# Softmax denominators from the ones half of the value tile, with their logarithms moved across partitions by DMA

**Profiler page.** One profiled execution on the slowest core, in us unless ns is written; L12 is line 12 of the kernel. 1 busy time (PEld: TensorE's weight loads), 2 busy tenths in 40 slices (PEclk: granted clock), 3 DMA queues, 4 the chain that ended last, 5 costly groups with the idle time before them and its releaser, 6 DMA issues.

```text
span 1285.1 us, 43225 instructions
## 1 busy us (share of the span) xinstructions
PE 1246.9 (97%) x15904; PEld 925.3 (72%) x15905; DVE 997.0 (78%) x2436; ACT 796.7 (62%) x1795; POOL 413.3 (32%) x268
## 2 busy tenths in 40 slices
PE   7999999999999999999999999999999886999998
PEld 5566776777667666776677777777766555999998
DVE  2767888888888888888888888888888866777776
ACT  3366666666666666666666666666666664555555
POOL 0000322232232232232232222222222247666666
PEclk8999999999999999999999999999999988999999
DMA  9432333333333333333333333333330003543332
GB/s 389 159 105 79 92 93 92 93 92 93 92 92 93 92 93 93 92 93 93 93 92 92 93 93 92 93 93 92 93 92 16 15 17 83 139 112 101 105 98 66
DMA packets 95146, 124.80 MB, mean 97 GB/s; under 512 B 56619, under 2 KB 77149, under 8 KB 94592
## 3 DMA queue, kind: packets, MB, share of 16 engines
q1 hardware_dynamic: 38400, 102.47, 25.1%
q0 software_dynamic: 56576, 19.93, 7.4%
HBM read 101.27 MB, written 20.82 MB: 95 GB/s over the span
## 4 chain that ended last, share of the span: by engine, by line
PE 81%; DVE 7%; issue 4%; DVEq 3%; DMA 1%; ACT 1%; POOL 1%; SPq 0%; POOLq 0%; ACTq 0%
PE bank_emb L476 21%; PE bank_s L533 9%; PE bank_x L547 7%; PE bank_y L456 7%; PE bank_s L620 4%; PE bank_s L597 4%; PE bank_z L456 4%; PE bank_y L632 3%; PE bank_y L650 3%; DVEq L1776 3%; DVE home_x L1780 3%; PE bank_z L580 2%; PE bank_s L456 2%; PE bank_s L826 1%; PE bank_y L673 1%
## 5 line engine op out<-in xcount | busy, mean ns | idle before, releaser
L1843 POOL DMA_INDIRECT expert_rows<-row_sb,placei x128 | 282.9, 2210 | 568.8 <-issue 400.7
L476 PE MATMUL bank_emb<-home_x 128*128 128x256 f32 (+1 forms) x1216 | 341.8, 395 | 6.0 <-DMA home_x<-in_x_main 6.0
L476 PEld LDWEIGHTS bank_emb<-home_x 128*128 128x128 f32 (+1 forms) x1216 | 211.7, 191 | 88.7 <-issue 63.1
L1308 DVE TENSOR_TENSOR home_s<-bank_s,con 97x776 f32<-97x776 f32 x256 | 239.5, 957 | 20.2 <-PE bank_s L533 20.0
L1860 POOL DMA_INDIRECT out_tokens<-yo,tok x104 | 120.6, 1160 | 73.2 <-issue 49.1
L1325 DVE TENSOR_REDUCE mx<-bank_s 97x8 f32<-97x776 f32 x128 | 117.8, 962 | 31.4 <-PE bank_s L597 31.3
L1060 ACT ACTIVATE home_s<-bank_s 97x776 f32<-97x776 f32 x128 | 97.6, 815 | 59.5 <-PE bank_s L620 59.3
L533 PE MATMUL bank_s<-qm,xn 32*97 32x452 f32 x1024 | 130.5, 577 | 1.6 <-DVE vp L1315 1.2
L547 PEld LDWEIGHTS bank_x<-home_s,vp 97*32 97x32 f32 x4096 | 89.6, 110 | 33.0 <-issue 29.2
L547 PE MATMUL bank_x<-home_s,vp 97*32 97x97 f32 x4096 | 111.7, 248 | 1.4 <-DVE vp L1315 1.2
L826 PE MATMUL bank_s<-w2e,home_s 128*128 x832 | 110.3, 276 | 0.0
(11 more groups left out here) (291 smaller groups left out, 2359.7 us busy)
## 6 DMA issues: line engine op xcount, KB each, us to landing
home_x<-in_x_main SPq DMA_DIRECT2D x96, 768.0 KB, 4.4
home_x<-expert_rows SPq DMA_DIRECT2D x104, 129.0 KB
w1e<-in_exp_w SPq DMA_DIRECT2D x1, 2576.0 KB, 11.7
txt<-in_txt_t SPq DMA_DIRECT2D x32, 64.0 KB, 3.7
w2e<-in_exp_w SPq DMA_DIRECT2D x1, 2048.0 KB, 16.2
expert_rows<-row_sb,placei POOLq DMA_INDIRECT x128, 8.8
out_tokens<-yo,tok POOLq DMA_INDIRECT x104
home_x<-in_x_tail SPq DMA_DIRECT2D x32, 48.0 KB, 3.2
```

The source lines that it names most:

```text
L476: mm = pe.matmul(banks["emb"][:, 0:NPG], wtok[0:k, c, :], x_sb[0:k, c, :], start=(c == 0), stop=(c == KC - 1))
L1308: ins = dve.tensor_tensor(sm[:, k % 2, 2 * h:2 * h + 2, :], pair(h), decay, ALU.mult)
L1843: pool.indirect_dma_start(out=rows[:, :], out_offset=bass.IndirectOffsetOnAxis(ap=placei[:, k, c:c + 1], axis=0), in_=row_sb[:, k, c, E:E ...
```

**Timings so far.**

| What | Before |
|---|---|
| time, median of 3 runs (lowest to highest) | 1286.33 us (1285.09 to 1290.25) |
| profiled execution: its time; span of its trace | 1287.28 us; 1285.1 us |
| TensorE matmul busy | 1246.9 us (97%) |
| VectorE busy | 997.0 us (78%) |
| ScalarE busy | 796.7 us (62%) |
| GpSimd busy | 413.3 us (32%) |
| mean granted TensorE clock | 0.989 of full speed |

**Reference program.**

```python
h = tok(x)                                  # patches @ W, class token, times pos_embed
h = jnp.concatenate([h, txt], axis=1)       # 128 samples x 97 tokens x 128
h = h + retention(_layernorm(h))            # "A": 8 heads of 16, decay mask, gate
h = h + ffn(_layernorm(h))                  # "B" and "C"

def ffn(x):
    q = (x @ Wq + bq).reshape(b, s, 8, 16)  # k, v alike
    scores = jnp.einsum('bqhd,bkhd->bhqk', q, k) / 4
    attn = jax.nn.softmax(scores, axis=-1)
    o = jnp.einsum('bhqk,bkhd->bqhd', attn, v).reshape(b, s, d) @ Wo + bo
    t = _layernorm(x + o, ln1_g, ln1_b).reshape(b * s, d)
    probs = jax.nn.softmax(t @ gate_W + gate_b, axis=-1)
    idx, gw = jnp.argmax(probs, axis=-1), jnp.max(probs, axis=-1)
    # out: expert idx of 8 (128 -> 512 gelu -> 128) applied to t, times gw
```

**Patch.** Three things change together.

- `b_sums` is gone. `vp2` is filled with ones where it had zeros, and `b_mix` writes the even heads' products to one bank (`B.even`) and the odd heads' to another (`B.odd`), each with `start` and `stop` set. In `B.even` 16 partitions of each 32 hold an even head's output and the other 16 its sums; in `B.odd` it is the other way round.
- ScalarE takes a logarithm from each bank (`b_den_log`, with 0 and 1 for scale and bias on the partitions not wanted), copies the even outputs out (`b_numer_even`), and issues eight transfers per group that move the logarithms by 16 partitions (`b_move`); VectorE merges the odd outputs (`b_numer`); Exp gives the reciprocals, and `b_divide` multiplies in SBUF.
- The order of the steps on TensorE, ScalarE and VectorE, the groups that they serve and the bank table are new, in the loop and behind it. `yo` shares its memory with `qx` and `kx`.

Below, the TensorE order of the loop is whole; of the orders of ScalarE and VectorE only the steps around the change are shown.

```diff
-        qx = sb("qx", [P, 2, N])
-        kx = sb("kx", [P, 2, N])
+        home_q = sb("home_q", [P, 4 * N])
+        qx, kx = view(home_q, 0, 2, N), view(home_q, 2 * N, 2, N)
+        yo = view(home_q, 0, SLOTS, P)
         qx_col = sb("qx_col", [P, 4])
         mark = sb("mark", [P, 4])
         kx_bias = sb("kx_bias", [P, 4])
-        yo = sb("yo", [P, SLOTS, P])
         rden = sb("rden", [P, N])
+        den_log = sb("den_log", [P, 2, N])
+        numer = sb("numer", [P, 2, N])
+        log_moved = sb("log_moved", [P, N])
         o2 = sb("o2", [P, N])
...
-            def b_sums(g, k):
-                ps = use(g, "B.den") if k == 0 else banks[BANK_OF[g, "B.den"]]
+            def b_mix(g, k):
+
+                if k == 0:
+                    read(pe, g, "B.v")
+                    use(g, "B.even")
+                    use(g, "B.odd")
+                ps = (banks[BANK_OF[g, "B.even"]], banks[BANK_OF[g, "B.odd"]])
                 for h in range(2):
                     read(pe, g, f"B.shifted{k}.{h}")
-                for o in range(2):
-                    for r in range(4):
-                        src = pt[:, k, r, :].rearrange("p (c o t) -> p c o t", c=2, o=2)[:, :, o, :]
-                        mm = pe.matmul(ps[32 * r:32 * r + 32, 2 * k * S:(2 * k + 2) * S],
-                                       const("den", S)[:, 32 * o:32 * o + 32], src, start=(o == 0), stop=(o == 1),
-                                       skip_group_check=True)
-                if k == 1:
-                    done(mm, g, "B.den")
-
-            def b_mix(g, k):
-                if k == 0:
-                    read(pe, g, "B.v")
-                for h in range(2):
-                    read(pe, g, f"B.shifted{k}.{h}")
-                ps = use(g, "B.o") if k == 0 else banks[BANK_OF[g, "B.o"]]
                 for c in (2 * k, 2 * k + 1):
                     t = slice(c * S, (c + 1) * S)
                     for o in range(2):
                         j = 2 * (c % 2) + o
                         for r in range(4):
                             v = vp2[:, c, r, :, :].rearrange("p a b -> p (a b)")[:, 32 * o:32 * o + 32]
-                            mm = pe.matmul(ps[32 * r:32 * r + 32, t], v, pt[:, k, r, j * S:(j + 1) * S],
-                                           start=(o == 0), stop=(o == 1), skip_group_check=True)
+                            mm = pe.matmul(ps[o][32 * r:32 * r + 32, t], v, pt[:, k, r, j * S:(j + 1) * S],
+                                           start=True, stop=True, skip_group_check=True)
+                        if c == 3 and o == 0:
+                            done(mm, g, "B.even")
                 if k == 1:
-                    done(mm, g, "B.o")
+                    done(mm, g, "B.odd")

             def b_wo(g):
-                read(pe, g, "B.o")
+                pe.wait_ge(s_o2, g + 1)
                 product(g, "B.wo", woc[:], o2[:])
...
             for i in range(FIRST, STEADY):
+                at(ahead, i, 18, 19)
+                at(b_var, i - 2)
+                at(a_mix, i - 1, 0)
+                at(a_scores, i - 1, 3)
+                at(a_mix, i - 1, 1)
+                at(b_k, i - 2)
+                at(ahead, i + 1, 0, 2)
+                at(b_q, i - 2)
                 at(a_scores, i - 1, 2)
-                at(b_sums, i - 3, 0)
-                at(b_sums, i - 3, 1)
-                at(a_mix, i - 1, 1)
+                at(ahead, i + 1, 2, 3)
+                at(a_gate, i - 1)
+                at(ahead, i + 1, 3, 6)
+                at(b_scores, i - 2, 1, first=True)
+                at(a_mix, i - 1, 2)
+                at(a_mix, i - 1, 3)
+                at(a_center, i)
+                at(ahead, i + 1, 6, 7)
+                at(b_scores, i - 2, 0)
+                at(b_values, i - 2)
+                at(b_wo, i - 3)
+                at(a_yvar, i - 1)
+                at(ahead, i + 1, 7, 8)
+                at(b_max_t, i - 2, 0)
+                at(b_max_t, i - 2, 1)
                 at(c_rank, i - 4)
-                at(ahead, i + 1, 0, 1)
-                at(b_q, i - 2)
-                at(a_scores, i - 1, 3)
-                at(ahead, i + 1, 1, 2)
-                at(a_center, i)
-                at(a_mix, i - 1, 2)
-                at(b_mix, i - 3, 0)
-                at(b_mix, i - 3, 1)
-                at(a_mix, i - 1, 3)
-                at(b_scores, i - 2, 1, first=True)
-                at(ahead, i + 1, 2, 4)
-                at(b_wo, i - 3)
+                at(c_rows, i - 3, 0)
                 at(a_var, i)
-                at(ahead, i + 1, 4, 6)
-                at(b_scores, i - 2, 0)
-                at(a_yvar, i - 1)
-                at(ahead, i + 1, 6, 7)
+                at(ahead, i + 1, 8, 9)
+                at(c_rows, i - 3, 1)
+                at(b_shifted, i - 2, 0)
+                at(ahead, i + 1, 9, 10)
+                at(a_q_real, i)
                 at(a_q_imag, i)
-                at(a_q_real, i)
-                at(b_max_t, i - 2, 1)
-                at(ahead, i + 1, 7, 8)
+                at(b_shifted, i - 2, 1)
+                at(ahead, i + 1, 10, 11)
+                at(a_out, i - 1)
                 at(b_hrows, i - 2)
-                at(c_rows, i - 3, 1)
-                at(b_shifted, i - 2, 1)
-                at(a_out, i - 1)
-                at(b_max_t, i - 2, 0)
-                at(b_values, i - 2)
-                at(ahead, i + 1, 8, 9)
-                at(a_scores, i, 1, first=True)
-                at(c_rows, i - 3, 0)
-                at(ahead, i + 1, 9, 11)
+                at(a_scores, i, 0, first=True)
+                at(b_mix, i - 2, 0)
+                at(b_mix, i - 2, 1)
+                at(ahead, i + 1, 11, 14)
+                at(a_scores, i, 1)
                 at(b_center, i - 1)
-                at(a_gate, i)
-                at(ahead, i + 1, 11, 12)
-                at(a_scores, i, 0)
-                at(ahead, i + 1, 12, 14)
-                at(b_var, i - 1)
                 at(ahead, i + 1, 14, 18)
...
             def b_value_rows(g):
                 ps = full(act, g, "B.v")
+                if g:
+                    full(act, g - 1, "B.odd")
                 drain(act.copy(vp2[:].rearrange("p g q o e -> p (g q o) e")[:, :, 0:DH],
                                ps[0:S, 0:512].rearrange("p (q e) -> p q e", e=DH)), g, "B.v")

@@ -1055,17 +1047,39 @@
                 name = f"B.shifted{k}.{h}"
                 full(act, g, name)
                 if g:
-                    full(act, g - 1, "B.den")
-                    full(act, g - 1, "B.o")
+                    full(act, g - 1, "B.odd")
                 drain(act.activation(pt[:, k, 2 * h:2 * h + 2, :], pair(h), ACT.Exp), g, name)

-            def sums_log(g):
-                ps = full(act, g, "B.den")
-                drain(act.activation(rden[:], ps[:, 0:N], ACT.Ln), g, "B.den")
+            def b_den_log(g, o):
+
+                ps = full(act, g, "B.odd" if o else "B.even")
+                if g:
+                    act.wait_ge(s_moved, 128 * g)
+                act.activation(den_log[:, o, :], ps[:, 0:N], ACT.Ln, bias=const("odd" if o else "even"),
+                               scale=const("even" if o else "odd")).then_inc(s_dlog[o], 1)
+
+            def b_numer_even(g):
+                ps = full(act, g, "B.even")
+                if g:
+                    read(act, g - 1, "B.odd")
+                drain(act.mul(numer[:, 0, :], ps[:, 0:N], const("even")), g, "B.even")
+
+            def b_move(g):
+
+                for o in range(2):
+                    act.wait_ge(s_dlog[o], g + 1)
+                if g:
+                    act.wait_ge(s_rden, g)
+                for r in range(4):
+                    low, high = slice(32 * r, 32 * r + 16), slice(32 * r + 16, 32 * r + 32)
+                    act.dma_start(log_moved[low, :], den_log[high, 0, :]).then_inc(s_moved, 16)
+                    act.dma_start(log_moved[high, :], den_log[low, 1, :]).then_inc(s_moved, 16)

             def sums_reciprocal(g):
-                read(act, g, "B.den")
-                act.activation(rden[:], rden[:], ACT.Exp, scale=-1.0).then_inc(s_rden, 1)
+                act.wait_ge(s_moved, 128 * (g + 1))
+                if g:
+                    act.wait_ge(s_o2, g)
+                act.activation(rden[:], log_moved[:], ACT.Exp, scale=-1.0).then_inc(s_rden, 1)
...
             for i in range(FIRST, STEADY):
...
-                at(sums_log, i - 3)
+                at(b_move, i - 3)
...
                 at(sums_reciprocal, i - 3)
...
+                at(b_value_rows, i - 2)
...
+                at(b_exp, i - 2, 0, 0)
+                at(b_exp, i - 2, 0, 1)
...
+                at(b_exp, i - 2, 1, 1)
                 at(b_exp, i - 2, 1, 0)
-                at(b_exp, i - 2, 1, 1)
...
+                at(b_den_log, i - 2, 0)
+                at(b_numer_even, i - 2)
+                at(b_den_log, i - 2, 1)
...
-                at(b_value_rows, i - 2)
...
-                at(b_exp, i - 2, 0, 1)
```

(310 more changed lines are left out.)

124 lines of the change are left out of this document (39 added, 85 removed), and 18 rows, old and new, of the table USES.

**Estimate beforehand.** The prediction took TensorE to bound the loop and summed 1286.3 - 43 (sums removed) + 3 (cost behind the loop) to about 1246 us; it forecast 1247 us, with a range of 1236 to 1264.

**Outcome.** Run time went up by 20.1%.

The kernel after takes 1545.72 us (median of 10 runs, 1538.26 to 1553.15), the kernel before 1287.83 us beside it. The ratio is 1.2007, with a 95% interval of 1.198 to 1.2034: a fifth slower.

A forecast was written before the change was run, and what follows sets the result against it.

The forecast's parts named there:

- TensorE is the bound, and the other engines have room for what is added: In the loop: TensorE busy all 31.86 us; ScalarE's 8.4 us free absorb eight issues unless each exceeds 1.05 us.
- The transfers land in 3.2 us and cost nothing in the loop: In the loop: the eight transfers land in about 3.2 us, have part of a turn for it, and cost nothing.
- 32 matmuls, 1.46 us a turn, fall out, about 43 us in effect: TensorE's sums: removing 32 matmuls per turn saves 1.46 us each turn, 46.7 us at full gain, about 43 us expected.
- Behind the loop it costs 3 to 4 us: Behind the loop, last group's bare chain: one transfer latency with the extra ScalarE steps costs 3 to 4 us.
- The rival for the other side: New order in the loop: VectorE idles 5.7 us beside 26.8 of work, turn 32.5, kernel 1307 us; slower over 0.5%: 0.07.

**Why the prediction was wrong.**

**The main cause.** The kernel became a fifth slower (1287.83 to 1545.72 us). The eight transfers per group that move the logarithms make it slower, by their issue: in each turn of the loop ScalarE spends 7.2 us on issuing them, directly ahead of the logarithm in the layer norm of the B attention (the B norm), which TensorE needs. TensorE waits 4.0 us and then runs at a granted clock of 0.50 for 4 us and 0.66 for 2, which by an estimate from these figures costs another 2.7 us (4 x 0.50 + 2 x 0.34). That is 6.7 of the 7.2 us by which the turn (38.87 us) exceeds that of the same kernel without transfers (31.65 us). The rest lies in the same place: from shortly ahead of the wait until the clock is full again TensorE takes 12.36 us, against 4.93 us without transfers. Leaving out only the transfers brought the kernel from 1546 to 1298 us. Adding only eight such transfers per turn to the kernel before, in its old order and with nobody waiting for them, brought it from 1287 to 1452 us.

**TensorE is the bound, and the other engines have room for what is added.** True of the kernel before. The step that failed is how the room was counted. The prediction took ScalarE's idle time over the whole turn, 8.4 us, divided it by eight, and said that issues below 1.05 us each would not lengthen the turn. They took about 0.90 us each (7.2 us for eight), below that bound, and cost 241 us. The idle time of a turn lies in pieces, none of which was as long as the hold: without transfers the longest in the turn read is the 1.80 us ahead of the B norm's logarithm. What counts is how long TensorE can go on without the step behind the issues; that was about 3.3 us, the 7.2 us of issuing less the wait of 4.0. With half the transfers the issues took 3.6 us a turn in the median and up to 5.4 us, TensorE waited 0.8 us in 18 of 25 turns, and the kernel took 1356 us: most of the cost sets in once the hold outlasts that reserve. Issuing them four steps later gave 1488 us, with a wait of some 4 us (95.5 us in 23 waits) for the keys instead.

**The transfers land in 3.2 us and cost nothing in the loop.** The latency was indeed covered: they landed in 4.7 us (median), and the exponential that reads them never idled in the loop for them. But the price was put on the landing, and it was the issue that had to be paid. The landing has its own price only once the issue leaves ScalarE: issued by SyncE the kernel took 1391 us and by GpSimd 1400 us. They went out 5 to 6 us after the data was ready, behind older work in those engines' lists (patch loads that wait for their buffers, and scatters), and ScalarE idled 4.1 and 2.8 us for them in the turns read. On GpSimd they also stood ahead of the copy of the text tokens, and TensorE's larger wait came by that way (49.3 us in 23 waits, against 14.0 us behind the data). How fast the kernel would be with the issues in time and off ScalarE was not tried.

**32 matmuls, 1.46 us a turn, fall out, about 43 us in effect.** The piece of the sums did go, but the gain was not 43 us. Without transfers, where nothing holds the loop up, the turn is 31.65 us against 31.86, and the loop reaches its last embedding matmul 4.0 us earlier (980.5 against 984.5 us). Counted from the start of each piece to the start of the next, the sums took 1.35 us of the old turn (1.46 us in the chain of waits), and the other pieces together grew by 1.14 us: the 38 embedding instructions take 9.3 instead of 8.6 us, the value projection 1.21 instead of 0.87 us, the transpose of h 0.65 instead of 0.44 us and the values' products 1.49 instead of 1.34 us, while some others got shorter. The separate banks are not what lengthened the values' products: while they alternate between the banks, eight of them take 0.17 us, as eight in one bank did before. Most of the 0.15 us lies at the change to the next piece, now a matmul of 128 rows. What in the new order makes the other pieces longer was not settled.

**Behind the loop it costs 3 to 4 us.** Too little by ten times. From the last embedding matmul to the first expert matmul the kernel took 124.4 us, against 87.9. Without transfers it was 105.2, so 17.3 us come with the new order and split (the granted clock there was 0.78 against 0.91), and 19.2 us with the transfers.

**The rival for the other side.** The prediction's strongest rival was a badly fitting order: VectorE, with 26.8 us of work and as much idle time as before, would make the turn 32.5 us and the kernel 1307 us. Without transfers the kernel took 1298 us, 0.8% slower than before and not faster, so the new order and split are indeed a loss. That the size came near is luck: the turn was 31.65 us, VectorE's work in it was 26.15 us, against 26.16 before, and the loss lies behind the loop (17.3 us), not in it. The larger loss came from the issues, which the prediction had set aside.

The Trainium skill, in "Perfetto Trace Analysis", section "DMA Instruction — HWDGE (DVE, Sync)", says that the issuing sequencer is free again only when the descriptors have been generated, and that the generator is locked for one user at a time. The trace agrees on the first: ScalarE started its next instruction within 0.1 us of the last issue's end. The second fits it, but no run here shows it: ScalarE's issues took 0.96 to 1.54 us while SyncE issued the last patch load and the text load, and 0.61 us at the end of the row, but with all eight on SyncE's own queue one of them took 1.41 us as well, with none of ScalarE's beside it.

The Trainium skill, in "DMA: Bandwidth & Descriptors", section "Anatomy of one DMA — SWDGE (gpsimd) path", puts sequencer dispatch at about 50 ns and calls descriptor generation small; that is told for the GpSimd path. No run here divides an issue into these parts. As a whole it took 0.49 us on GpSimd (median) and 0.61 to 0.76 us on ScalarE (medians of the runs with eight) for 24 KB, and times eight that was not small.

**What to carry to other kernels.**

A DMA issue is an instruction of the engine that issues it: price it at what it took here, 0.5 to 0.9 us, times the number of issues, and ask which step stands behind it in that engine's list and how long the bounding engine can go on without that step. A matmul taken out of a fully busy TensorE did not give back its length here, as the pieces around it grew, so run the new order once without the new cost to see what it yields alone.

**What the runs showed of the hardware.**

- An issue of 24 KB over 16 partitions on ScalarE took 0.51 us at the least. The median was 0.68 to 0.76 us in the kernel after, where the issues fall beside SyncE's last loads (2.75 us the longest), and 0.61 us in the runs with the issues four steps later or in the kernel before. GpSimd issued the same transfers in 0.49 us each (median). They landed in 4.3 us in the median, but in one turn the last of them took 8.49 us.
- A standstill of TensorE of 3.9 us per turn was followed by 4 us at a granted clock of 0.50 and 2 us at 0.66, so that 4.0 us of waiting cost 6.7 us by the estimate above. A wait of 0.83 us, with half the transfers, was followed by 2 us at 0.50 and 2 us at 0.70, while the clock was 1.00 in the turn behind, which shows no wait.
- Matmuls with 97 x 32 weights that changed between two PSUM banks after every eight kept their pace: 56 of them took 1.20 us from start to start, and 64 into one bank 1.34 us.
- A delay of TensorE can be booked as busy time: with half the transfers, eight score matmuls took 1.99 us instead of 1.01 in a turn that shows no wait and the full clock.
